# A graph layer and a Mamba block in one kernel: the call order of all four engines laid out anew

**Profiler page.** The page is one execution under the profiler, slowest core; times in us unless marked ns, Lnnn a source line. Parts: engine busy times, 40 slices in busy tenths (PEclk is TensorE's granted clock), DMA queues, the critical chain, the costliest instruction groups (busy, mean ns, idle before and its releaser), DMA issues.

```text
span 219.0 us, 3236 instructions; the slowest of 8 cores (213.1 to 219.0 us)
## 1 busy us (share of the span) xinstructions
PE 182.7 (83%) x920; PEld 120.5 (55%) x920; DVE 149.8 (68%) x447; ACT 128.2 (59%) x326; POOL 92.4 (42%) x128
## 2 busy tenths in 40 slices
PE   0029679896899899999997989599999949899983
PEld 0014235554355544544546667486878628688973
DVE  0453566666576834288189999968289996976893
ACT  2224446766557912549976997815677834978310
POOL 7330111111232632002462445804384864768662
PEclk9999999999589999999999999855589996999999
DMA  5899999999870000000200020000011100200102
GB/s 115 280 359 324 327 288 362 287 309 347 304 263 14 0 4 0 0 0 1 46 3 1 0 49 3 0 0 0 0 39 27 32 1 3 48 1 0 52 20 78
DMA packets 11153, 21.84 MB, mean 100 GB/s; under 512 B 1152, under 2 KB 4352, under 8 KB 11136
## 3 DMA queue, kind: packets, MB, share of 16 engines
q1 hardware_dynamic: 11136, 21.65, 31.7%
HBM read 19.55 MB, written 1.05 MB: 94 GB/s over the span
## 4 chain that ended last, share of the span: by engine, by line
PE 39%; DVE 27%; DMA 15%; issue 8%; ACT 4%; SPq 3%; POOL 2%; POOLq 0%; DVEq 0%; ACTq 0%
DMA work<-in_adj_t 15%; PE bank L1200 9%; PE bank L1234 6%; DVE graph L924 4%; DVE graph L974 3%; PE bank L1247 2%; PE bank L1350 2%; PE bank L1294 2%; DVE Mx L954 2%; DVE state L965 2%; DVE xdtb L938 2%; PE bank L1353 2%; PE bank L1351 2%; PE bank L1356 2%; DVE ch L880 2%
## 5 line engine op out<-in xcount | busy, mean ns | idle before, releaser
L1200 PE MATMUL bank<-graph,xd 128*128 128x512 f32 x80 | 42.4, 675 | 5.7 <-DVE xd L786 5.7
L760 DVE TENSOR_TENSOR graph<-graph,work 128x512 f32<-128x512 f32 (+7 forms) x26 | 22.3, 864 | 19.3 <-DMA work<-in_adj_t 19.2
L514 ACT ACTIVATE graph<-graph 128x512 f32<-128x512 f32 (+7 forms) x26 | 19.9, 767 | 23.7 <-DVE graph L760 23.6
L352 POOL TENSOR_TENSOR rsd<-deg,half 128x1 f32<-128x1 f32 x16 | 9.5, 596 | 52.0 <-DVE deg L773 52.0
L924 DVE SCALAR_TENSOR_TENSOR graph<-graph,w_late 128x512 f32<-128x512 f32 x36 | 30.4, 848 | 0.5 <-ACT graph L575 0.3
L1214 PE MATMUL bank<-ident,graph 128*128 128x128 f32 x120 | 15.9, 277 | 17.7 <-ACT graph L514 15.8
L1200 PEld LDWEIGHTS bank<-graph,xd 128*128 128x128 f32 x80 | 16.3, 217 | 23.7 <-issue 19.7
L1214 PEld LDWEIGHTS bank<-ident,graph 128*128 128x128 f32 x120 | 13.5, 141 | 24.8 <-issue 17.5
L524 ACT ACTIVATE graph<-bank 128x512 f32<-128x512 f32 (+3 forms) x36 | 18.7, 529 | 9.9 <-PE bank L1214 9.8
L1294 PE MATMUL bank<-xnT,w_late 128*128 128x512 f32 x40 | 23.0, 662 | 0.0
L1234 PE MATMUL bank<-graph,xd 128*128 128x512 f32 x48 | 22.4, 598 | 0.0
(11 more groups left out here) (113 smaller groups left out, 388.5 us busy)
## 6 DMA issues: line engine op xcount, KB each, us to landing
graph<-in_adj SPq DMA_DIRECT2D x5, 448.0 KB, 11.0
work<-in_adj_t SPq DMA_DIRECT2D x5, 448.0 KB, 12.8
graph<-in_adj SPq DMA_DIRECT2D x5, 384.0 KB, 14.8
work<-in_adj_t SPq DMA_DIRECT2D x5, 384.0 KB, 13.3
graph<-in_adj SPq DMA_DIRECT2D x5, 320.0 KB, 10.9
work<-in_adj_t SPq DMA_DIRECT2D x5, 320.0 KB, 11.6
graph<-in_adj SPq DMA_DIRECT2D x6, 256.0 KB, 6.7
work<-in_adj_t SPq DMA_DIRECT2D x6, 256.0 KB, 7.0
```

What stands on the lines that cost most here:

```text
L514: a_.activation(cols, cols, ACT.Relu, accum_out=rsp[:, j, slot:slot + 1]).then_inc(relu_done, 1)
L760: v_.tensor_tensor(cols, cols, at[n % RING][:, 0:(b - a) * P], ALU.add).then_inc(added, 1)
L1200: ins = t_.matmul(p_lap[q][:, :], xd[:, k, :], S_[:, k, q * LT:(q + 1) * LT], start=(k == 0), stop=(k == KT - 1))
```

**Starting point.**

- median of 3 runs: 222.04 us (221.38 to 222.68)
- the profiled execution: 220.59 us
- its span, slowest core: 219.0 us
- TensorE matmul busy: 182.7 us (83%)
- VectorE busy: 149.8 us (68%)
- ScalarE busy: 128.2 us (59%)
- GpSimd busy: 92.4 us (42%)
- mean granted TensorE clock, slowest core: 0.929

**Reference program.**

```python
# x: (8, 2048, 128); adj: (2048, 2048), the same for every core
def gnn(H, W, A):
    HW = H @ W
    A_norm = relu((A + A.T) * 0.5)
    D = sum(A_norm, axis=1)
    d = D ** -0.5                                  # 0 where D is 0
    L = eye(N) - d[:, None] * A_norm * d[None, :]
    return relu(L @ HW)

def mamba2(x, ...):
    z, xBC, dt = split(x @ W_in)
    xBC = silu(conv_b + causal_conv4(xBC, conv_w))
    xh, B, C = split(xBC)                          # 4 heads of 64, state of 64
    dt = softplus(dt + dt_bias); dA = dt * -exp(A_log)
    # 16 chunks of 128 tokens: A_cum = cumsum(dA) within a chunk
    Y = (C B^T * exp(segsum(dA))) @ (xh * dt) + C @ state * exp(A_cum) + xh * D
    # state of the next chunk = state * exp(A_cum[-1]) + B^T (exp(A_cum[-1] - A_cum) * xh * dt)
    Y = Y * silu(z)
    Y = Y * rsqrt(mean(Y * Y) + eps) * norm_w
    return (Y @ W_out) @ W_lin + b_lin

x = x + gnn(layernorm(x), W, adj)
x = x + mamba2(layernorm(x), ...)
```

**Patch.** Loops over rows become explicit calls, and the lists of all four engines are given in a new order. `product(k, q)` enters one strip of row k by itself, so that strips stand between mirrors and later work. A mirror waits for the pieces that it reads and no longer for the whole row. `degree` is split into `degree` and `diagonal`. Six of the product's strips of quarter 3 now stand behind `steps(1)`. Two of ScalarE's calls that load a table ahead (`table(ACT.Silu, 0)`, `table(ACT.Exp, 1)`) and one before `silu_z(2, 0)` no longer stand where they stood, and the list's `table` calls stand in other places.

```diff
-            def into_product(k):
+            def mirror(m):
+                k, i0, i1 = ORDER[m]
+                pe.wait_ge(relu_done, piece_with(i1 - 1, k) + 1)
+                if m == WC_SLOT:
+                    pe.wait_ge(wc_done, 1)
+                wait(pe, mir_done, m - 3)
+                for i in range(i0, i1):
+                    ins = t_.transpose(p_mir[m % 4][:, (i - i0) * P:(i - i0 + 1) * P],
+                                       S_[:, i, k * P:(k + 1) * P], ident[:, :])
+                ins.then_inc(mir_mm, 1)
+            def product(k, *qs):
                 pe.wait_ge(diag_done, k + 1)
                 pe.wait_ge(xd_done, k + 1)
-                for q in range(LQ if k < PROMPT else 1):
+                for q in qs:
                     ins = t_.matmul(p_lap[q][:, :], xd[:, k, :], S_[:, k, q * LT:(q + 1) * LT],
                                     start=(k == 0), stop=(k == KT - 1))
-                return ins
+                    if k == KT - 1:
+                        ins.then_inc(lap_mm, 1)
-            for j in range(KT):
-                if j < KT - 1:
-                    pe.wait_ge(relu_done, pieces_to(j + 1))
-                    for k, i0, i1 in MIRRORS[j]:
...
-                for k in range(ENTERED[j], ENTERED[j + 1]):
-                    ins = into_product(k)
...
+def piece_with(j, i):
+    return next(n for n, (row, a, b) in enumerate(PIECES) if row == j and a <= i < b)
...
 # TensorE, the list
+            mirror(18)
+            mirror(19)
+            product(7, 1)
+            product(7, 2)
+            product(5, 3)
+            mirror(20)
...
+            mirror(34)
+            mirror(35)
+            product(12, 0)
+            product(13, 0)
+            product(14, 0)
+            product(15, 0)
+            product(10, 1)
-            late_strips(1, 8, 9)
             gnn_weights(0)
-            late_strips(1, 9, 16)
-            late_strips(2, 8, 9)
+            product(14, 1)
+            product(13, 1)
+            product(9, 2)
+            product(11, 1)
+            product(8, 1)
+            product(12, 1)
+            product(10, 2)
             normed(0)
-            late_strips(2, 9, 10)
+            product(8, 2)
             steps(0)
             project(0, 0)
-            late_strips(2, 10, 12)
+            product(15, 1)
             project(0, 2)
             cum_sums(0)
-            late_strips(2, 12, 14)
+            product(12, 2)
             parts_t(0)
             project(0, 1)
+            gnn_weights(1)
             decay_l(0, 0)
             decay_e(0, 0)
-            gnn_weights(1)
-            late_strips(2, 14, 16)
-            late_strips(3, 8, 9)
+            product(11, 2)
             project(0, 4)
+            product(13, 2)
+            product(11, 3)
+            product(14, 2)
+            product(8, 3)
+            project(0, 3)
+            product(15, 2)
...
 # VectorE, the load phase
-            stats(0)
-            for j in range(KT):
-                for k in range(SUMMED[j], SUMMED[j + 1]):
-                    add(k)
...
-                degree(j, j > BEHIND)
+            degree(5)
+            diagonal(5)
+            add(15)
+            normed_x(5)
+            degree(6)
+            add(16)
+            diagonal(6)
+            normed_x(6)
+            add(17)
+            degree(7)
...
 # ScalarE, group 0
             exp_e(0, 0)
-            exp_l(0, 0)
-            table(ACT.Silu, 0)
+            silu_z(0, 1)
             silu_x(0, 0)
-            fall_l(0, 1)
-            silu_z(0, 1)
             norm2(1)
```

More of the change, by code:

```diff
@@ L269, in wait, with gated @@
                 eng.wait_ge(s, value)
-        def has(g, c=0):
-            return 0 <= g < NG and c < SIZES[g]
+        def gated(j, t):
+            return (gate_done[j], t + 1) if t < POOL_GATES else (late_gate_done[j], t + 1 - POOL_GATES)
         def tokens(g):
@@ L353, in _, with clear_operands, clear_pads @@
                 g_.tensor_tensor(dinv[:, j:j + 1], deg[:, 1, j:j + 1], half[:, 0:1], ALU.pow).then_inc(dinv_done, 1)
[L354 to L361, removed]
+            def clear_operands():
+                g_.memset(xdtb[:, :, :], 0.0).then_inc(consts_pool, 1)
+            def clear_pads():
+                pool.wait_ge(w_mm, 1)
+                for j in range(3):
+                    ins = g_.memset(xraw[j][:, 0:PAD], 0.0)
+                ins.then_inc(pads_done, 1)
             def rs2_pow(f):
@@ L505, in _, with relu, mirrored, a_exp @@
             a_ = nc.scalar
[L507 to L517, removed]
-            for j in range(KT):
[L519 to L529, removed]
+            def relu(n):
+                j, a, b = PIECES[n]
+                act.wait_ge(added, n + 1)
+                cols = S_[:, j, a * P:b * P]
+                slot = n - pieces_to(j)
+                a_.activation(cols, cols, ACT.Relu, accum_out=rsp[:, j, slot:slot + 1]).then_inc(relu_done, 1)
+            def mirrored(m):
+                k, i0, i1 = ORDER[m]
+                act.wait_ge(mir_mm, m + 1)
+                slot = pieces_to(k + 1) - pieces_to(k) + i0 // 4
+                a_.activation(S_[:, k, i0 * P:i1 * P], p_mir[m % 4][:, 0:(i1 - i0) * P], ACT.Copy,
+                              accum_out=rsp[:, k, slot:slot + 1]).then_inc(mir_done, 1)
+            def a_exp():
+                act.wait_ge(consts_pool, 1)
+                act.wait_ge(w_landed, 16)
+                a_.activation(aexp[:, :], aexp[:, :], ACT.Exp).then_inc(aexp_done, 1)
             def table(func, n):
@@ L617, in square @@
                 a_.activation(ysq[:, j, own], xs[:, j, out_tokens(t)], ACT.Square).then_inc(sq_done[j], 1)
+            relu(0)
+            relu(1)
+            relu(2)
+            relu(3)
+            relu(4)
+            relu(5)
+            mirrored(0)
+            relu(6)
+            mirrored(1)
+            relu(7)
+            mirrored(2)
+            relu(8)
+            relu(9)
+            mirrored(3)
+            relu(10)
+            mirrored(4)
+            relu(11)
+            mirrored(5)
+            relu(12)
+            mirrored(6)
+            mirrored(7)
+            mirrored(8)
+            relu(13)
+            mirrored(9)
+            mirrored(10)
+            mirrored(11)
+            relu(14)
+            mirrored(12)
+            mirrored(13)
+            mirrored(14)
+            relu(15)
+            mirrored(15)
+            relu(16)
+            mirrored(16)
+            relu(17)
+            mirrored(17)
+            mirrored(18)
+            mirrored(19)
+            relu(18)
+            mirrored(20)
+            mirrored(21)
+            relu(19)
+            mirrored(22)
+            mirrored(23)
+            mirrored(24)
+            relu(20)
+            mirrored(25)
+            mirrored(26)
+            mirrored(27)
+            relu(21)
+            mirrored(28)
+            relu(22)
+            mirrored(29)
+            relu(23)
+            mirrored(30)
+            mirrored(31)
+            relu(24)
+            mirrored(32)
+            mirrored(33)
+            relu(25)
+            mirrored(34)
+            mirrored(35)
             graph_product(0)
             norm2(0)
-            graph_product(1)
             normed_t(0)
+            a_exp()
             exp_dt(0)
@@ L752, in stats, with add, degree @@
                 v_.bn_aggr(mv1[:, j, :], st1[:, j, :]).then_inc(mv1_done, 1)
[L754 to L762, removed]
+            def add(n):
+                j, a, b = PIECES[n]
+                dve.wait_ge(piece_in[n], 32)
+                cols = S_[:, j, a * P:b * P]
+                v_.tensor_tensor(cols, cols, at[n % RING][:, 0:(b - a) * P], ALU.add).then_inc(added, 1)
+            def degree(j):
                 dve.wait_ge(relu_done, pieces_to(j + 1))
@@ L855, in steps_in @@
                                         ALU.min).then_inc(nab_done, 1)
-            def links(f, first, end):
-                for n in range(first, end):
-                    link(f, n)
             def link(f, n):
@@ L1000, in result @@
                 ins.then_inc(out_done, 1)
+            stats(0)
+            add(0)
+            add(1)
+            stats(1)
+            add(2)
+            add(3)
+            stats(2)
+            degree(0)
+            add(4)
+            diagonal(0)
+            normed_x(0)
+            add(5)
+            degree(1)
+            stats(3)
+            add(6)
+            diagonal(1)
+            add(7)
+            normed_x(1)
+            add(8)
+            degree(2)
+            add(9)
+            normed_x(2)
+            diagonal(2)
+            stats(4)
+            degree(3)
+            diagonal(3)
+            out_weights()
+            stats(5)
+            add(10)
+            normed_x(3)
+            stats(6)
+            stats(7)
+            add(11)
+            add(12)
+            degree(4)
+            diagonal(4)
+            normed_x(4)
+            add(13)
+            stats(8)
+            add(14)
```

(212 more changed lines are left out.)

558 lines of the change are left out of this document (268 added, 290 removed).

**Estimate beforehand.** Bounds: DMA arrival and TensorE's alternating mirrors and rows in the load phase, then TensorE's late strips and waits for VectorE's chain. 1.5 + 1.8 + 2.5 = 5.8 us off 222.04 us; predicted 216.5 us, range 210 to 223.5 us.

**After the run.** Faster: a run takes 6.6% less time than it did.

The new kernel takes 207.28 us (median of 4 runs, 206.48 to 208.17) against 222.01 us of the kernel before: a ratio of 0.934, 95% interval 0.930 to 0.938, or 14.7 us less.

A forecast was written before the change was run, and what follows sets the result against it.

The forecast's parts named there:

- The load phase: Load phase: degrees ahead of some additions and mirrors freed piece by piece save 1.5 us of TensorE's 5.7 us waits.
- The row of four strips: Load phase, kernel before: one row took 6.64 us, the next 3.60 us; cited with the waits for a scaled x.
- Two strips fewer ahead of the weights of group 1: Behind the load: two late strips fewer on the path to VectorE's chain of group 1, 1.8 us off.
- The six strips moved into the later gaps: Six strips (5.3 us) fill TensorE's 6.5 us waits for dA; with a better kept clock, 2.5 us off.
- the rest: Behind the load: nothing counted beyond the 2.5 us, because VectorE is busy 26.29 of 30 us and 19.85 of 25 us.
- The strongest way to the other side: Dropped ScalarE table loads and moved strips delay work, half-speed stretch grows: about 225 us; slower by over 0.5% had 0.18.

**Why the prediction was wrong.**

The direction was right, the size was not: 5.8 us off 222.04 us were forecast (216.2 us, put on record as 216.5 us) and 14.7 us came.

The load phase was counted with 1.5 us. With the load phase of before put back, the new kernel took 208.10 us against 207.28 us: 0.8 us, which the spread of the runs does not tell from nothing, nor from 1.5 us. TensorE's waits for a scaled x fell from 5.7 to 3.0 us, but its mirrors' wait for ScalarE's relu rose from 15.8 to 21.7 us, VectorE waited up to 6.2 us for one piece of x, and the slowest core starts the graph weights at 80.5 us, after 80.7 us. The row of four strips that took 6.64 us where the next took 3.60 us was read as a matter of order; that core's granted clock was at half from 55 to 62 us.

Two strips fewer ahead of the weights of group 1 were counted with 1.8 us. These weights start at 96.1 us and no longer at 97.9 us, 1.8 us earlier. The size came out, partly by luck: from the weights of group 0 to those of group 1 (17.2 us before, 15.6 us after) three strips are gone, 2.6 us at 0.88 us each, one of them moved ahead of the weights of group 0, and TensorE stands idle there for 0.9 us, where it had no pause before.

The six strips moved into the later gaps, with the clock that a busier TensorE keeps, were counted with 2.5 us. This was too small: put back ahead of the step sizes of group 1 in the new kernel, they cost 5.9 us, and with them a wait of TensorE for dA (2.3 us) and a long half-speed stretch on three of eight cores came back. Three of the six had not stood as far ahead in the kernel before, so 5.9 us may be somewhat too much.

The step that failed is the next one: nothing was counted for the rest, since VectorE was busy for 26.29 of 30 us and so seemed full. That busy time was partly waiting. In the chain of small VectorE operations that leads from the step sizes to dA, an operation on 16 elements took 0.17 us alone and a mean of 0.50 to 0.66 us in three lines, the longer ones while GpSimd was at work. Over the kernel before, VectorE's operations behind the load phase were 16.1 us longer than undisturbed, 8.75 us of it under GpSimd's thirteen long operations (bias, gates, sums of squares). The new order lets these meet VectorE far less (2.33 us), and VectorE's busy time fell from 149.8 to 143.9 us for the same 447 instructions.

So the main cause of the outcome is TensorE's wait for dA, at the end of that chain, and the clock that fell behind it. In the old order TensorE waited 6.5 us for dA in three places, and on six of eight cores its granted clock was then at half for 10.2 to 20.5 us; in the new order it does not wait for dA at all, and no core has a half-speed stretch of over 6.8 us behind the load phase. That GpSimd's long operations held the chain up, and that ending this can bring as much as the whole change, one run shows: with GpSimd's thirteen long operations replaced by fills that read nothing (13.6 us instead of 18.3 us), and all calls in the old order, the kernel took 206.57 us instead of 221.4 us (ratio 0.9354, 0.9268 to 0.9439), TensorE waited 0.8 us for dA, and no core had a long half-speed stretch.

The granted clock's own part is 4 us or more: TensorE kept busy with idle products in two of these waits took 216.71 us (ratio 0.9815, 0.9721 to 0.9909), and four of its cores still fell to half speed for 10.2 us. One core of that run never fell behind the load phase. From its first graph weights to its end it took 130.3 us; the five cores of the kernel before with 20.5 us at half speed took 138.2 to 138.4 us, and the two cores of the new kernel that never fell took 121.3 and 121.4 us. By these few cores the clock makes some 8 us and the order, at full clock, some 9 us more.

The Trainium skill, page "SBUF — State Buffer", section "SBUF: two separate sides", says that VectorE and GpSimd share a pair of ports as an exclusive lock: between a VectorE operation with two inputs in SBUF and a GpSimd operation that reads SBUF, the one that starts first holds the pair for its whole length and the other is blocked. The traces agree: a link with two such inputs took 1.24 us beside a gate and 0.17 us alone, the two gates beside it took 2.80 us where one takes 1.26 us undisturbed, and fills, which read nothing, held VectorE up by 0.7 us in all where the operations that they replaced held it up by 8.75 us. The profile books this waiting as busy time. Links with one input in SBUF were stretched as well (one from 0.16 to 0.78 us beside gates).

The new order needs more than GpSimd's part of it. With the chains of groups 1 and 2 broken up again by other calls the new kernel took 213.94 us, with chains and strips both put back 215.97 and 216.62 us, though VectorE was held up no more than in the new kernel (9.3 to 9.4 us against 9.8 us). Each of these reopens TensorE's wait for dA, by 2.0 to 3.8 us. Conversely, strips and unbroken chains moved alone into the kernel before took 224.32 us: there GpSimd's order stayed, VectorE was held up for 15.9 us as before, and on one core the chain had to wait 5.2 us for the transposes of a chunk whose operations had been put ahead of it. The gains are not a sum of parts: whatever leaves TensorE waiting for dA costs the wait and, on some or most of the cores, then the clock.

The strongest way to the other side, that dropped table loads of ScalarE and the moved strips delay other work while the half-speed stretch grows, did not come. The tables of ScalarE are loaded eight times behind the load phase in both kernels, 1.28 us each, and the half-speed stretch shrank.

What stays open: GpSimd's new order was not tried by itself with its real operations, so how much of the 14.7 us it carries alone is not shown; with chains and strips put back, all the rest of the new order together carried some 5 us. Nor is it shown how much of the gain with the fills comes from GpSimd being 4.7 us less busy, or from the zeros that the fills leave.

**What to carry to other kernels.**

A busy engine is not always working: compare the time of the same small operation at different places, and where it varies threefold, look at what the other engine does meanwhile. Keep long GpSimd operations on SBUF away from the stretches in which VectorE's chain of small operations sets the pace, or give the work to an engine that does not collide. On the engine that waits for the chain, put independent work into the wait, since it can hold the clock as well as the time; here this paid with the rest of the new order, and moved alone, with the chain unbroken, it did not (224.3 us).

**What the runs showed of the hardware that had not been expected.**

In the kernel before, TensorE had the same idle of 2.44 to 2.45 us in its wait for dA of group 2 on all eight cores (its other idles in the 25 us ahead of it were 1.3 us and less). On five cores 20.5 us at half the clock followed at once, although TensorE was busy without a pause for that time; a sixth fell 6 us later, for 10.2 us; two kept full speed there. These two ended at 213.1 and 213.8 us of span, the others at 217.1 to 219.0 us. Eighteen passes of idle products (2.27 us) in that wait moved the fall to 145 to 149 us on four of eight cores and halved it to 10.2 us; a fifth fell for 6.8 us.
